# Graph attention over sorted edges: supersteps of 512 edges in batches of three, and node maxima picked by one 27-column matmul a tile

### What does this kernel compute?

```python
h = (x @ W).reshape(N, H, C)                       # N = 6250, H = 8 heads of C = 32
a_src = jnp.einsum('nhc,hc->nh', h, att_src)
a_dst = jnp.einsum('nhc,hc->nh', h, att_dst)
alpha = jax.nn.leaky_relu(a_src[src] + a_dst[dst], 0.2)
amax = jax.ops.segment_max(alpha, dst, num_segments=N)
ex = jnp.exp(alpha - amax[dst])
denom = jax.ops.segment_sum(ex, dst, num_segments=N)
msg = h[src] * (ex / (denom[dst] + 1e-16))[:, :, None]
out = jax.ops.segment_sum(msg, dst, num_segments=N)
# bias, residual, elu, layer norm, then top-1 routing to 8 experts with a capacity
```

### What does the change do?

A superstep is now 512 edges (four tiles) and a batch holds three, so that a batch still has 12 tiles. The schedule covers every block with whole windows, so the formula for the batches, ceil(floor((100000 + 49 (STEP - 1)) / STEP) / UN), gives 82 in place of 74. The registers loaded for a batch go from 14 to 6. One matmul with 27 columns a tile yields the three parts of the node maxima side by side, and a new operation of VectorE, `join_parts`, adds them from PSUM into SBUF. A superstep's sum takes four matmuls in PSUM before it is added to `acc`. The order in VectorE's list is changed, edges are loaded further ahead with four semaphores in turn, and some small tiles of a later stage share memory.

```diff
@@ -25,11 +25,11 @@
 
 HEADS, HC = 8, 32
 GC = HC + 1
-SUB = 2
+SUB = 4
 STEP = SUB * P
-UN = 6
+UN = 3
 RW = 8
-RB = 16
+ES = 4
 NJ = SUB * UN
 NA = 10
 NQ = 6
...
-    MODM = 171
+    assert STEP == 512 and 2 * UN + 2 == RW and (NWIN + 1) * STEP <= ed.shape[0] and srcw.shape == (P, NWIN * SUB) and NWIN < TS
+    MODM = 342
     FARK = 1024
     assert NWIN < FARK
-    assert RING == 24 and all((w * MODM) >> 12 == w // RING for w in range(NWIN + 1))
+    assert RING == 12 and all((w * MODM) >> 12 == w // RING for w in range(NWIN + 1))
...
             def row_regs(eng, regs, t):
-                eng.load(regs, btab[:, bass.ds(t * RB, RW + UN)])
+                eng.load(regs, btab[:, bass.ds(t * RW, 2 * UN)])
                 return split_regs(eng, regs)
 
             def split_regs(eng, regs):
                 return ([eng.snap(q, min_val=0, max_val=NB - 1) for q in regs[0:UN]],
-                        [eng.snap(q, min_val=0, max_val=OFFT) for q in regs[RW:RW + UN]])
-
-            LEAD = 7
-            AHEAD = 4
+                        [eng.snap(q, min_val=0, max_val=OFFT) for q in regs[UN:2 * UN]])
+
+            LEAD = 15
+            AHEAD = 2
+            assert EIR > LEAD and 3 * UN - 1 <= RING - AHEAD
...
+                    wait_for(sp, s_ei[t % ES], 16 * UN * (t // ES))
+                    own(sp, gate_sp)
                     for u in range(UN):
                         sp.dma_start(ei[:, t % EIR, u * SUB:(u + 1) * SUB, :].rearrange("p s c -> p (s c)"),
-                                     ed[bass.ds(e0[u], STEP), :].rearrange("(p s) c -> p (s c)", s=SUB)).then_inc(s_ei[t % EIR], 16)
+                                     ed[bass.ds(e0[u], STEP), :].rearrange("(p s) c -> p (s c)", s=SUB)).then_inc(s_ei[t % ES], 16)
...
-                    last = min(NBATCH, 3 * g + 2 if UN * (g + 1) + AHEAD <= RING else g + LEAD + 1)
+                    last = min(NBATCH, 4 * g + 2 if UN * (g + 1) + AHEAD <= RING else g + LEAD + 1)
...
-                    wait_for(pe, d_c, N_C * t)
+                    wait_for(pe, d_nm, t)
                     for j in range(NJ):
-                        for i in range(3):
-                            mm = pe.matmul(bNM[:, j * 9:j * 9 + 9], ohb[:, r % 2, j, :], lmb[:, i, j, :], start=(i == 0), stop=(i == 2))
+                        mm = pe.matmul(bNM[:, j * 27:(j + 1) * 27].rearrange("p (i c) -> p i c", c=9), ohb[:, r % 2, j, :], lmb[:, :, j, :],
+                                       start=True, stop=True)
                     mm.then_inc(p_nm, 1)
...
-                nm = bNM[:, 0:NJ * 9].rearrange("p (j c) -> p j c", c=9)
+                def join_parts(t, r, n):
+                    dve.wait_ge(p_nm, t + 1)
+                    wait_for(dve, d_c, N_C * t)
+                    dve.tensor_reduce(nm[:, :, :], bNM[:, 0:NJ * 27].rearrange("p (j i c) -> p j c i", i=3, c=9), AX_X, ALU.add).then_inc(d_nm, 1)
 
                 def presence(t, r, n):
-                    dve.wait_ge(p_nm, t + 1)
+                    dve.wait_ge(d_nm, t + 1)
                     dve.tensor_scalar(t8[:, :], nm[:, :, HEADS], BIG, -BIG, ALU.mult, ALU.add).then_inc(d_c, 1)
...
-                            wait_for(dve, p_agg, NQ * (t - 1) + u + 1)
+                            wait_for(dve, p_agg, NQ * (t - 1) + (u + 1) * NQ // UN)
...
-                    (0, edge_marks), (0, shift_bias), (2, zeroed), (3, accumulate([4])), (0, scan_marks), (2, with_dst), (2, alpha), (0, one_hot(0)),
-                    (2, less_max), (3, accumulate([5])), (2, bounded), (2, blocks), (0, one_hot(1)),
-                    (1, presence), (2, weigh([0, 1])), (2, rescale), (0, scan), (1, candidates), (1, of_superstep),
-                    (1, with_adst), (2, weigh([2, 3])), (0, last_marks), (1, leaky), (2, accumulate([0])), (1, running), (0, last_max),
-                    (2, accumulate([1])), (1, final), (0, last_max_part(0)), (1, before), (1, node_max_part(0)), (2, weigh([4, 5])),
-                    (0, last_max_part(1)), (1, change), (1, node_max_part(1)), (2, accumulate([2])), (0, last_max_part(2)),
-                    (1, node_max_part(2)), (0, last_max_part(3)), (1, node_max_part(3)), (2, accumulate([3]))])
+                    (0, edge_marks), (0, shift_bias), (2, zeroed), (0, scan_marks), (2, with_dst), (2, alpha), (0, one_hot(0)),
+                    (2, less_max), (3, accumulate([2])), (2, bounded), (2, blocks), (0, one_hot(1)),
+                    (1, join_parts), (2, weigh([0])), (1, presence), (2, rescale), (0, scan), (1, candidates), (1, of_superstep),
+                    (1, with_adst), (2, weigh([1])), (0, last_marks), (1, leaky), (1, running), (0, last_max),
+                    (2, accumulate([0])), (1, final), (0, last_max_part(0)), (1, before), (1, node_max_part(0)), (2, weigh([2])),
+                    (0, last_max_part(1)), (1, change), (1, node_max_part(1)), (2, accumulate([1])), (0, last_max_part(2)),
+                    (1, node_max_part(2)), (0, last_max_part(3)), (1, node_max_part(3))])
```

More of the change, by code:

```diff
@@ L95, in build @@
     RING = PH * UN
-    EIR = 12
+    EIR = 16
     NB = -(-N // P)
@@ L106, in build @@
     TS = 4 * P
-    BT = NBATCH * UN + 4
+    BT = max(NBATCH * UN, NB * HEADS)
     NG6 = -(-NWIN // UN)
     assert NBATCH * UN <= TS and NWIN + NB - 1 <= NBATCH * UN and D == HEADS * HC
-    assert STEP == 256 and (NWIN + 1) * STEP <= ed.shape[0] and srcw.shape == (P, NWIN * SUB) and NWIN < TS
-    MODM = 171
+    assert STEP == 512 and 2 * UN + 2 == RW and (NWIN + 1) * STEP <= ed.shape[0] and srcw.shape == (P, NWIN * SUB) and NWIN < TS
+    MODM = 342
     FARK = 1024
     assert NWIN < FARK
-    assert RING == 24 and all((w * MODM) >> 12 == w // RING for w in range(NWIN + 1))
+    assert RING == 12 and all((w * MODM) >> 12 == w // RING for w in range(NWIN + 1))
     assert BT >= NB * HEADS
@@ L156, in build @@
         epst = sb("epst", [P, 1])
-        tabs = sb("tabs", [P, NBATCH * RB], I32)
-        btab = tabs[0:1, :]
+        tabs = sb("tabs", [P, (NBATCH + NG6) * RW], I32)
+        btab = tabs[0:1, 0:NBATCH * RW]
         etab = tabs[1:2, 0:NBATCH * RW]
@@ L163, in build @@
         ei = sb("ei", [P, EIR, NJ, 3], I32)
-        s_ei = [sem(f"s_ei{r}") for r in range(EIR)]
+        s_ei = [sem(f"s_ei{r}") for r in range(ES)]
         s_etab, s_tabs = sem("s_etab"), sem("s_tabs")
@@ L293, in by_batch @@
                     return listed(k)[:, 0:NBATCH * UN].rearrange("a (b u) -> a b u", u=UN)
-                brow = btab.rearrange("a (b c) -> a b c", c=RB)
+                brow = btab.rearrange("a (b c) -> a b c", c=RW)
                 pool.dma_start(etab.rearrange("a (b c) -> a b c", c=RW)[:, :, 0:UN], by_batch(0)).then_inc(s_etab, 16)
                 pool.dma_start(brow[:, :, 0:UN], by_batch(1)).then_inc(s_tabs, 16)
-                pool.dma_start(brow[:, :, RW:RW + UN], by_batch(2)).then_inc(s_tabs, 16)
-                pool.dma_start(brow[:, :, UN:RW], by_batch(3)[:, :, 2 * UN - RW:UN]).then_inc(s_tabs, 16)
+                pool.dma_start(brow[:, :, UN:2 * UN], by_batch(2)).then_inc(s_tabs, 16)
+                pool.dma_start(brow[:, :, 2 * UN:RW], by_batch(3)[:, :, UN - 2:UN]).then_inc(s_tabs, 16)
                 pool.dma_start(bbase[:, :], sched_f.rearrange("(a p) q -> a (p q)", a=1)[:, 0:BT].to_broadcast([P, BT])).then_inc(s_tabs, 16)
@@ L551, in build @@
             cand = sb2("cand", [P, NJ, HEADS])
+            nm = sb2("nm", [P, NJ, HEADS + 1])
+            d_nm = sem2("d_nm")
             cm = sb2("cm", [P, UN, HEADS])
@@ L664, in _ @@
             def _(act):
-                regs_d = [act.alloc_register(f"act_d{u}") for u in range(RW + UN)]
+                regs_d = [act.alloc_register(f"act_d{u}") for u in range(2 * UN)]
                 def scale_old(t, r, n):
@@ L672, in take_asrc @@
                 def take_asrc(t, r, n):
-                    upto = act.value_load(btab[:, bass.ds(t * RB + RW - 1, 1)], min_val=1, max_val=NWIN)
+                    upto = act.value_load(btab[:, bass.ds(t * RW + RW - 1, 1)], min_val=1, max_val=NWIN)
                     _, off = row_regs(act, regs_d, t)
@@ L851, in edge_marks @@
                     e = ei[:, r]
-                    dve.wait_ge(s_ei[r], 16 * UN * (n + 1))
+                    dve.wait_ge(s_ei[r % ES], 16 * UN * (EIR // ES * n + r // ES + 1))
                     dve.tensor_tensor(nl[:, :, :], e[:, :, 1].unsqueeze(2).to_broadcast([P, NJ, 2]), e[:, :, 0:3:2],
@@ L1000, in change @@
                     dve.tensor_tensor(dfm[:, r % 2], mold[:, :], mfv[:, :, 1], ALU.subtract).then_inc(d_c, 1)
-                regs_b = [dve.alloc_register(f"dve_b{u}") for u in range(RW + UN)]
+                regs_b = [dve.alloc_register(f"dve_b{u}") for u in range(2 * UN)]
                 def blocks(t, r, n):
@@ L1110, in build @@
             assert o <= NB * D and NT == P // 2 and NB * (D + 1) <= PH * NJ * ROW
-            lo_i = sb3("lo_i", [P, NB], I32)
+            lo_i = srcs[:, 2 * NT + P + 9 * NB:2 * NT + P + 10 * NB]
```

(4 more changed lines are left out.)

### Where does the old version spend its time?

How to read it: one execution, slowest core, us unless ns; L and a number is a source line. 1 busy time by engine, 2 the same in 40 slices (tenths; PEclk the granted TensorE clock), 3 DMA queues, 4 the chain that set the end, 5 groups by cost and what they waited for, 6 DMA issues and landing times. The chain is left out here.

```text
span 1929.1 us, 45461 instructions
## 1 busy us (share of the span) xinstructions
PE 1497.5 (78%) x10627; PEld 1073.6 (56%) x10627; DVE 1277.5 (66%) x4336; ACT 958.5 (50%) x3113; POOL 919.5 (48%) x990
## 2 busy tenths in 40 slices
PE   5616787777777778777777777785936999999997
PEld 4515555555555555555555555542924667666665
DVE  6526777777777777777777777779862455445444
ACT  3555666666666666666666666524651211221121
POOL 0256777666666666666666665033002432232211
PEclk9858778788788777878788878788557999999999
DMA  6344444333343333333333433060586622233300
GB/s 206 105 120 101 111 110 103 96 99 100 88 100 98 93 98 98 92 96 93 98 99 88 103 97 89 2 204 14 119 141 206 187 86 56 96 98 84 102 6 6
DMA packets 164826, 192.35 MB, mean 100 GB/s; under 512 B 81941, under 2 KB 131968, under 8 KB 164540
## 3 DMA queue, kind: packets, MB, share of 16 engines
q0 software_dynamic: 46304, 128.59, 25.3%
q1 hardware_dynamic: 117788, 61.90, 12.9%
q10 hardware_dynamic: 576, 0.39, 0.1%
HBM read 164.36 MB, written 35.61 MB: 104 GB/s over the span
## 5 line engine op out<-in xcount | busy, mean ns | idle before, releaser
L660 POOL DMA_INDIRECT G<-table,srcs x782 | 744.0, 951 | 371.5 <-issue 199.6
L805 PE MATMUL bank<-x_sb,oh 128*128 128x264 f32 x1776 | 639.9, 507 | 200.2 <-DVE x_sb L1020 187.3
L805 PEld LDWEIGHTS bank<-x_sb,oh 128*128 128x128 f32 x1776 | 399.8, 246 | 324.7 <-issue 219.6
L1020 DVE TENSOR_TENSOR x_sb<-G,bank 128x512 f32<-128x512 f32 x444 | 285.4, 684 | 24.0 <-issue 13.2
L1043 DVE TENSOR_TENSOR acc<-acc,bank 128x264 f32 x444 | 189.4, 427 | 148.9 <-PE bank L805 114.6
L1623 ACT ACTIVATE G<-bank,b1s 128x465 f32<-128x465 f32 (+1 forms) x128 | 85.7, 669 | 386.9 <-PE bank L1596 386.9
L717 ACT ACTIVATE dist<-iota_n,drel 128x128 bf16<-128x128 f32 x740 | 223.5, 386 | 0.0
L1564 POOL DMA_INDIRECT out<-ohT,tabs x64 | 67.6, 1056 | 282.6 <-DVE ohT L1676 273.5
L1556 POOL DMA_INDIRECT acc<-rows_d,tabs x64 | 64.8, 1013 | 189.8 <-POOLq L1065 135.8
L701 ACT COPY ohT<-bank 128x768 bf16<-128x768 bf16 x148 | 111.0, 801 | 81.3 <-PE bank L774 77.2
L679 ACT COPY scm<-G 128x16 f32 x444 | 60.3, 214 | 153.7 <-issue 96.0
(11 more groups left out here) (263 smaller groups left out, 2435.2 us busy)
## 6 DMA issues: line engine op xcount, KB each, us to landing
G<-table,srcs POOLq DMA_INDIRECT x782
acc<-in_L_ffn_w SPq DMA_DIRECT2D x8, 1024.0 KB, 7.6
ei<-in_ed SPq DMA_DIRECT2D x444, 3.0 KB
table<-hrow SPq DMA_DIRECT2D x49, 132.0 KB, 1.7
rows_d<-G SPq DMA_DIRECT2D x7, 899.5 KB, 14.4
out<-rows_d SPq DMA_DIRECT2D x1, 6250.0 KB
rows_d<-acc SPq DMA_DIRECT2D x6, 1024.0 KB, 9.0
G<-in_x SPq DMA_DIRECT2D x3, 1664.0 KB, 17.9
```

Of the source, the lines that this page charges most:

```text
L660: pool.indirect_dma_start(Gf2[:, o:o + ROW], None, table, bass.IndirectOffsetOnAxis(srcs[:, w * SUB + j:w * SUB + j + 1], 0)).then_inc(s_g ...
L805: mm = pe.matmul(bAG[u % 2][:, 0:ROW], oh[:, r % 2, j, :], W[:, j * ROW:(j + 1) * ROW], start=(s == 0), stop=(s == SUB - 1))
L1020: dve.tensor_tensor(W4[:, u * SUB:(u + 1) * SUB].rearrange("p s h g -> p (s h) g")[:, :, 0:HC], g, e.unsqueeze(2).to_broadcast([P, SUB * H ...
```

### How long did it take before?

| what | value |
|---|---|
| median of 3 runs | 1928.16 us |
| profiled execution | 1930.85 us, span 1929.1 us |
| TensorE busy | 1497.5 us (78%), mean granted clock 0.831 |
| VectorE busy | 1277.5 us (66%) |
| ScalarE busy | 958.5 us (50%) |
| GpSimd busy | 919.5 us (48%) |
| tiles of 128 rows gathered | 782 |
| batches, supersteps | 74, 444 |

### What happened to the run time?

The kernel now needs 1.7% more time.

The kernel after took 1960.13 us (median of 4 runs, 1956.81 to 1962.62) beside 1927.82 us of the kernel before: 1.0168 times as long, with an interval of 1.015 to 1.0185. It is 32 us slower, where 11 us less had been forecast.

The account below looks back on a forecast made before the run. A loop between VectorE and TensorE, neither full, was taken as the bound. Savings less costs left about 1.6 us less a batch: 82 x 13.65 = 1119 us, 11 us less, so 1917 us, range 1868 to 1976 us.

Parts of the forecast that it names:

- setting the join off against shorter matmuls: Node maxima of a batch: 24 of 36 small matmuls saved, 0.7 us of TensorE, partly hidden; join costs about 0.5 us.
- the additions to the accumulator: VectorE, each batch: three of six additions to acc go, at 0.43 us each, saving 1.28 us.
- the time that VectorE stands while registers are loaded: VectorE, start of each batch: about half of the 1.05 us register stall goes, saving 0.5 us.
- Merging six weighings into three: VectorE, each batch: three weighing operations of 1024 columns instead of six of 512, saving an estimated 0.3 us.
- the later first matmuls: TensorE, each batch: first weighing takes 1.2 us, where TensorE could start after 0.7 us; a cost.
- the last addition: VectorE, end of batch: must wait for the whole 2.03 us of the last four tiles, formerly half; a cost.
- A price for a plain batch: Stage of the batches: 13.65 us for each of 82 batches, 1119 us in all, 11 us less than now.
- The named danger: Second superstep's addition waits for four tiles at TensorE's lower clock: loop 14.4 us, stage 1181 us, kernel 1979 us.

### Why was the prediction wrong?

The prediction expected a small gain (1917 us, 11 us less); the kernel became 1.0168 times as long, 32 us more.

- **The main cause is the join on VectorE.** On the old supersteps, the 27-column matmuls and the join alone made the kernel 1.0189 times as long (36 us). With the new supersteps but without the join it was only 1.0051 times as long (10 us). The join takes 0.49 us and moves what follows it by 0.4 to 0.5 us, in a list that TensorE waits for; the period of a batch grew by 0.50 us on the old supersteps and by 14.30 - 14.04 = 0.26 us on the new. VectorE's time in each batch, over the stage of the batches, shows the same:

| kernel | VectorE works, us | VectorE stands, us | period, us |
|---|---|---|---|
| before | 11.57 | 3.70 | 15.28 |
| join alone, old supersteps | 12.04 | 3.74 | 15.78 |
| new supersteps, no join | 10.30 | 3.75 | 14.04 |
| after (both) | 10.61 | 3.69 | 14.30 |

- **The step that failed: setting the join off against shorter matmuls.** The prediction counted 0.7 us of TensorE time saved a batch, "partly hidden", against about 0.5 us for the join. The saving was there, 1.07 us to 0.46 us, and it was hidden entirely: in the trace of the changed kernel TensorE ends these matmuls 1.0 us before VectorE asks for them. With the join alone on the old supersteps TensorE's wait for the first weighed rows grew from 2.59 to 3.69 us a batch (means from 400 to 1100 us), by 1.1 us, which is the saving and the join together. The Trainium skill, "TensorE: Matmul & The Clock Gate", section "Wait — 56ns, not 53.3ns?", says that the starts of successive matmuls never come closer than about 25 ns, however narrow they are. The traces agree that 36 narrow matmuls cost more than 12 wider ones (49.1 us / 1656 = 30 ns each for 9 columns, 22.6 us / 588 = 38 ns for 27), so the matmul half of the idea is sound; the time was taken from an engine that was waiting.

- **The supersteps: the sum was right in kind and too large.** The prediction wanted 1.63 us less a batch, from 15.28 to 13.65 us; it got 0.98. Without the join the kernel reached 14.04 us, and about 13.9 us would break even. Right were the additions to the accumulator (2.53 to 1.29 us a batch) and the time that VectorE stands while registers are loaded (1.02 to 0.56 us). Merging six weighings into three gave 0.14 us, not 0.3 us: two operations of 512 columns in a row took 1.28 us, and one of 1024 takes 1.22 us. Missing from the sum was a new wait of 0.56 us, VectorE standing for the matmuls that spread the node values to edges; it took back what the registers gave, so that VectorE stands as long in a batch as before. The new order of VectorE's list and the earlier loading of edges were not tested by themselves.

- **The sum itself does not come out.** The savings that the prediction names add up to 2.98 us a batch, with the matmuls counted in full. Its costs are 0.5 us for the join, 0.5 us for the later first matmuls and about 1.0 us for the last addition (half of 2.03 us); that leaves 0.98 us, not 1.6, and the prediction does not say which costs would be hidden. That 0.98 us is also what was measured is luck: the last addition's longer wait, for one, did not come (VectorE waited 1.94 us a batch ahead of its additions before, 1.79 us after). An earlier start, which is in no term, softened the loss: the first batch began 13.0 us sooner, of which 7 us were lost again in a longer first batch.

- **A price for a plain batch was used for all.** The median batch of the changed kernel is 13.83 us, but the mean is 14.30 us, because the first takes 27.2 us, the loop turns (where the loop over the batches starts its next round) take 17.5 to 18.1 us and some take about 15.2 us. In the kernel before the median was 15.11 and the mean 15.28 us, with 20.3 us for the first and 17.4 to 18.4 us at the turns.

- **Not all of the 0.26 us is shown to be the join's.** Of the 21 us between the changed kernel and the one without the join, 12.9 us lie in ordinary batches, 5.6 us at the three loop turns and 3.1 us in the batches right behind them; the first batch was 0.6 us shorter. At the turns VectorE stood a second time, for 1.9 to 2.3 us, which it did not without the join. But with no join and the first weighing cut in two it stood there for 1.5 to 1.6 us as well. What brings this second wait stayed open.

- **The named danger was a small part.** The prediction said that the kernel would be slower if the addition of the second superstep waited for four tiles at TensorE's lower clock, with 14.4 us a batch and 1979 us in all. The measured 14.30 us is near that figure, but came about mostly in another way. In most batches that addition waited 0 to 0.5 us; in nine of 81 it waited 0.7 to 1.1 us (in one of these, of 15.24 us, the granted clock was 0.50 over the first twelve records), and these nine took about 11 us more than nine median batches. The kernel without the join had three such batches, worth about 5 us. From 300 to 1200 us TensorE's mean granted clock was 0.86 with the change, with the join or without it, and 0.81 before, so the mean clock does not tell the two kernels with new supersteps apart.

- **The delay of TensorE's first matmuls does not explain it either.** With the first weighing cut in two (new supersteps, no join), so that TensorE started earlier, the kernel was 1.0161 times as long, against 1.0051 times uncut. With the join moved behind the first weighing it was 1.045 times as long. In both, most batches were about as long as without the edit, and more of them took 16.6 to 17.5 us, nine in the first (one without the cut) and 18 in the one profiled execution of the second. In one such batch of each TensorE ran the next sums at a granted clock of 0.50, eight records in 3.9 to 4.3 us where 2.0 us is the quick time, and VectorE waited 1.6 to 1.7 and 2.5 us at its additions. What decides which batches these are stayed open.

### What carries over to other kernels?

A saving on an engine that waits in every round was worth nothing here: look in the timeline at when the result is asked for, not at how long it takes. A sum that TensorE made in PSUM at no visible cost was moved to the engine that TensorE was waiting for. Write down how long that engine works and how long it stands in a round: here the second stayed at 3.7 us in four kernels, and only the first moved the time. Take a price per round from the mean of all rounds, with the first, the loop turns and the disturbed ones, and compare it with the break-even of the new number of rounds.

### What was unexpected of the hardware?

- Loading 14 registers from SBUF held VectorE for 1.05 us with table rows 64 bytes apart. With rows 56 bytes apart it held it 1.05 and 2.9 us in turn, and the kernel took 2025.58 us instead of 1960.8 us, with the join in both (the two kernels differ also in where two small tiles lie). The longer loads add up to 67 us over the batches, about the whole difference of 65 us. Six registers held it 0.54 us in the kernel after.

- An earlier start of TensorE after a wait can make a round longer. In five batches read in these kernels, after waits of 1.6 to 3.7 us, it ran the first four records of a batch's sums in anything from 1.16 to 2.12 us. In the two long ones among them they were quick (1.20 and 1.26 us) and the following sums slow. The Trainium skill, "TensorE: Matmul & The Clock Gate", section "What's actually happening", says that the clock has two levels, 1.2 and 2.4 GHz. The traces agree: eight records of the same sums took 2.03 us at a granted clock of 1.00 and 4.27 us at 0.50.
